# A two-layer decoder on 8 cores: the cross attentions rewritten, with turned projections, row tiles by heads and the interference folded into the keys

## What was changed

The projections of queries, keys (both layers) and of the first layer's values come out turned: the weights are stationary, so no rows are copied and turned. Scores use the 32 or 64 rows of one unit as a row tile, with two steps side by side (2 row by 2 column tiles), and no unit masks. In the first layer the interference of keys and of queries is folded into the keys, together with the four masks: `pair_mix` (4 matrices for each chunk), built by VectorE in three steps within the column attention from a row table that SP loads after the last scores. The first layer's keys are projected within the column attention in place of its dummy matmuls. Probabilities of the column attention are stored by heads. `attend` takes two steps at once, `output` is made in halves, the turned probabilities go to more banks and three buffers, and the last step's product is made on VectorE. Biases of three query chunks are added by ScalarE as Identity.

```diff
# ColumnAttention
+        self.mixing = mixing(ctx)                      # after the query and key weights: wk of the cross attention, 2 blocks
-                                   self.probT[rows, j, :].rearrange("p (n h) -> p h n", h=HEADS),
+                                   self.probT[rows, j, :].rearrange("p (h n) -> p h n", h=HEADS),
-            nc.scalar.copy(self.probT[:, 2 * q:2 * q + 2, :].rearrange("p j n -> p (j n)"), bank[:, self.TURNED, 0:2 * P]).then_inc(self.probT_done, 1)
+            nc.scalar.copy(self.probT[:, 2 * q:2 * q + 2, :].rearrange("p j (h n) -> p j h n", h=HEADS),
+                           bank[:, self.TURNED, 0:2 * P].rearrange("p (j n h) -> p j h n", j=2, h=HEADS)).then_inc(self.probT_done, 1)
+            if j == self.SETS.index(0):
+                pe.wait_ge(cross.kT_done, 1)
-        core.busy(pe, self.SCORES[1], 4)
+        cross.project_keys(pe, self.SCORES[1], range(1))
         average(1)
         turn_probs(2)
-        core.busy(pe, self.SCORES[2], 7)
+        cross.project_keys(pe, self.SCORES[1], range(1, KC))
         turn_probs(3)
# vector_softmax
-        for j in range(1, JS):
+        read_average(1)
+        cross.vector_keys(dve)
+        for j in range(2, JS):
# vector_values
+            if 2 <= g < 5:
+                self.mixing.large_step(dve, g - 2)
# CrossAttention
+    def project_turned(self, pe, out, blocks, c, source):
+        for k in range(KC):
+            self.core.stream.ready(pe, blocks[k // 2])
+            col = k % 2 * DM + c * P
+            mm = pe.matmul(out, self.core.stream.columns(blocks[k // 2], col, col + P), source[:, k, :], start=k == 0, stop=k == KC - 1, ...)
+    def mix_keys(self, pe, c):
+        pe.wait_ge(self.kT_done, self.once)
+        pe.wait_ge(self.mix_step, self.early.steps)
+        for m in range(4):
+            mm = pe.matmul(bank[:, self.MIXED[c], m * P:(m + 1) * P], self.early.pair_mix[:, c, m, :], self.KT[:, c, :], ...)
# scores(steps), for each i of 2
+                for w in steps:
+                    rows, _ = self.unit(w, i)
+                    for b in range(2):
+                        mm = pe.matmul(bank[b * SB:(b + 1) * SB, w % 4, i * 4 * SB:(i + 1) * 4 * SB],
+                                       self.QT[rows, c, b * SB:(b + 1) * SB], self.Kmask[rows, c, :, b * SB:(b + 1) * SB],
+                                       start=True, stop=True, skip_group_check=True, tile_position=(rows.start, b * SB))
# attend(*steps): for i, for b, for pair, for w in steps: one matmul of 64 columns in column tile r.start
# CrossAttention.tensor
+        query(0)
+        query(1)
         if self.mixed:
+            scores((0, 1))
+            query(2)
+            query(3)
+            pe.wait_ge(self.k_ready, 3)
+            scores((2, 3))
+            pe.wait_ge(self.q_ready_act, 3)
+            self.project_values(pe)
+            scores((4, 5))
+            pe.wait_ge(self.k_ready, KC)
+            turn_probs(0)
+            self.mix_values(pe)
+            turn_probs(1)
+            scores((6, 7))
+            ...
+            core.residual(pe, bank[:, 7, :], True)
+            turn_probs(2)
+            attend(0, 1)
+            turn_probs(3)
+            turn_probs(4)
+            attend(2, 3)
+            turn_probs(5)
+            turn_probs(6)
+            attend(4, 5)
+            output(0)
+            turn_probs(7)
+            attend(6, 7)
+        else:
+            scores((0, 1))
+            query(2)
+            query(3)
+            scores((2, 3))
+            ...
+            core.residual(pe, bank[:, 7, :], True)
+            core.busy(pe, 4, 8)
+            turn_probs(0)
+            turn_probs(1)
+            attend(0, 1)
+            turn_probs(2)
+            turn_probs(3)
+            output(0)
+            attend(2, 3)
+        output(1)
# CrossAttention.scalar
+        read_query(0)
+        if self.mixed:
+            self.scalar_mixed_keys(act, range(2, 3))
+        read_query(2)
+        if self.mixed:
+            self.scalar_mixed_keys(act, range(3, 4))
+        exponent(0)
+        read_query(3)
+        exponent(1)
+        exponent(2)
         for w in range(self.W):
+            if self.mixed and w + 3 < self.W:
+                exponent(w + 3)
             read_probT(w)
+            if w == 0 and self.mixed:
+                self.scalar_values(act)
+            if w == self.U:
+                read_output(0)
+        read_output(1)
# sync
+                stream.load(sp, attn0.rows[0] + RAW_SLOTS)
+                sp.wait_ge(attn0.scores_done, QUARTERS)
+                attn0.mixing.load(sp)                  # 1 MB and 0.25 MB, one row to all partitions
# tensor, after attn0
-                cross0.project_keys(pe)
-                cross0.project_values(pe, range(KC // 2))
+                for c in range(3):
+                    cross0.mix_keys(pe, c)
                 norm_a0.turn(pe)
-                cross0.project_values(pe, range(KC // 2, KC))
-                cross0.turn_keys(pe)
+                cross0.mix_keys(pe, 3)
                 norm_a0.ready(pe)
# scalar: the second layer's mask copies ahead of the norm's root
                 attn1.scalar(act, cross1)
+                cross1.scalar_keys(act)
                 norm_a1.root(act, ACT.Exp)
                 norm_a1.front(act)
-                cross1.scalar_keys(act)
# RowAttention.vector, group GROUPS - 2, after the low halves
+                cross.vector_keys(dve)
```

More of the change, by code:

```diff
@@ L702, in __init__ @@
+        self.first, self.chunk, self.past = (0, 0, 0) if mixed else (1, KC, 8)
+        self.once = self.first + 1
+        block = core.stream.block
+        keys = (self.k_done, self.chunk + KC)
+        self.wk = early.wk if mixed else [block(BLOCK, keys) for _ in range(2)]
+        self.wq_first = None
         if mixed:
-            self.inter, self.amp, self.same = small["inter"][:].rearrange("p (c j) -> p c j", c=KC), small["amp"], small["same"]
+            self.wv = None
         else:
-            self.v_bias = small["v_bias"]
@@ L711, in __init__ @@
[L711 to L717, removed]
@@ L719, in unit @@
[L719 to L723 removed]
+            self.wv = [block(KC * P, (self.v_done, self.once))]
+        self.wq = [block(BLOCK, (self.q_done, self.chunk + KC)) for _ in range(2)]
+        if mixed:
+            self.wv = [block(BLOCK, (self.v_done, self.once)) for _ in range(2)]
+        self.wo = [block(BLOCK, (self.out_done, 2 * self.first + i + 1)) for i in range(2)]
@@ new lines, in __init__, with turned_bank @@
+        self.last = (self.out_done, 2 * self.once)
+    def unit(self, w, i):
+        row = w % self.U * self.unit_rows
+        return slice(row, row + self.unit_rows), 2 * (w // self.U) + i
+    def turned_bank(self, w):
+        return w % 4 if w >= self.W - 4 else 4 + w % 2
+    def project_turned(self, pe, out, blocks, c, source):
+        for k in range(KC):
+            self.core.stream.ready(pe, blocks[k // 2])
+            col = k % 2 * DM + c * P
+            mm = pe.matmul(out, self.core.stream.columns(blocks[k // 2], col, col + P), source[:, k, :], start=k == 0, stop=k == KC - 1,
+                           skip_group_check=True)
+        return mm
@@ L811, in tensor @@
-        pe.wait_ge(self.k_ready, self.once)
-        pe.wait_ge(self.qT_done, self.once)
-        for w in range(3):
-            scores(w)
-            if w == 0 and self.mixed:
-                self.mix_values(pe)
-        for w in range(self.W):
-            if w + 3 < self.W:
-                scores(w + 3)
-            if w == 0:
-                core.busy(pe, 5, 12)
-            turn_probs(w)
-            if w > 0:
-                attend(w - 1)
-        attend(self.W - 1)
-        pe.wait_ge(self.q_ready, self.places + self.U)
@@ L880, in scalar, with read_query @@
         nc, core, bank, stream = self.nc, self.core, self.core.bank, self.core.stream
-        act.wait_ge(self.q_done, self.once)
-        nc.scalar.copy(self.q_rows[:], bank[:, 2, :]).then_inc(self.q_read, 1)
-        if self.mixed:
-            self.scalar_keys(act)
-            self.scalar_values(act)
+        def read_query(c):
+            act.wait_ge(self.q_done, self.chunk + c + 1)
+            nc.scalar.activation(self.QT[:, c, :], bank[:, self.QUERIES[c], 0:P], ACT.Identity, bias=self.biases[:, 2, c:c + 1]).then_inc(self.q_ready_act, 1)
@@ L967, in vector, with scored, top @@
-        for w in range(self.W + 1):
-            soften(w if w < self.W else None, w - 1 if w > 0 else None)
+        dve.wait_ge(self.q_done, self.chunk + 2)
+        nc.vector.tensor_scalar(self.QT[:, 1, :], bank[:, self.QUERIES[1], 0:P], self.biases[:, 2, 1:2], None, ALU.add).then_inc(self.q_ready_dve, 1)
+        def scored(w):
+            return bank[:, w % 4, :].rearrange("p (u k) -> p u k", u=8)
+        def top(w):
+            dve.wait_ge(self.scores_done, self.past + w + 1)
+            nc.vector.tensor_reduce(self.top[:, w % 4], scored(w), AX.X, ALU.max).then_inc(self.top_done, 1)
```

(13 more changed lines are left out.)

364 lines of the change are left out of this document (186 added, 178 removed).

## The program it belongs to

```
x = layernorm(x + L0_attn(x))         # attends along axis 0: 64 columns of 16 positions, 32 heads of 128, causal
x = layernorm(x + L0_xattn(x, ctx))   # 16 heads, 8 features, 4 superposed parts m
x = layernorm(x + L0_ffn(x))          # low-rank experts
x = layernorm(x + L1_attn(x))         # along axis 1: 64 tokens, 32 heads, 8 key groups, rotary, causal
x = layernorm(x + L1_xattn(x, ctx))   # 32 query heads of 16, 8 key heads
x = layernorm(x + L1_ffn(x))          # 16 routed experts

# L0_xattn; H=16 heads, dk=8, M=4, DM=512; column (h, d, m) of a projection is h*32 + d*4 + m
proj(x, W, b)  = (x @ W.T + b).reshape(b, s, H, dk, M)
interfere(y)   = y + 0.1*amp * einsum('bhsdi,hij->bhsdj', y, interference)
q, k, v        = interfere(proj(x)), interfere(proj(ctx)), interfere(proj(ctx))
scores         = einsum('bhqdm,bhkdm->bhqkm', q, k) / sqrt(dk)     # one softmax for each (h, m): 64 of them
out            = softmax_k(scores) applied to v ; out @ Wo.T + bo

# L1_xattn: Q = x@Wq+bq, K = ctx@Wk+bk, V = ctx@Wv+bv; 32 softmaxes of 64 x 64 for each sequence
```

## The kernel as it stood

| | us |
|---|---|
| median of 2 runs | 401.44 (391.61 and 411.27) |
| the profiled execution | 390.28 |
| its span, slowest core (core 1) | 388.4 |
| TensorE busy (matmuls) | 370.6 (95%) |
| VectorE, ScalarE, POOL busy | 174.3, 148.2, 39.8 |
| shares of the chain that ended last | TensorE 87%, VectorE 5%, ScalarE 4%, issue 2% |

### Its profile

One profiled execution on the slowest core, in us unless ns is written; L12 is line 12 of the kernel. 1 busy time (PEld: TensorE's weight loads), 2 busy tenths in 40 slices (PEclk: granted clock), 3 DMA queues, 4 the chain that ended last, 5 costly groups with the idle time before them and its releaser, 6 DMA issues.

```text
span 388.4 us, 5879 instructions; the slowest of 8 cores (383.9 to 388.4 us)
## 1 busy us (share of the span) xinstructions
PE 370.6 (95%) x2366; PEld 253.9 (65%) x2366; DVE 174.3 (45%) x335; ACT 148.2 (38%) x298; POOL 39.8 (10%) x42
## 2 busy tenths in 40 slices
PE   8999998999999999899999999999998799999994
PEld 8799986795656565667756566666676476544441
DVE  0144255456554442782442565544455362622222
ACT  1233332246435253454021365555665434211130
POOL 0000001000000011142100231122211040100000
PEclk9999999899999999999999999999999899999999
DMA  7999889133425779980356857888556401597600
GB/s 209 313 335 301 260 305 316 41 111 108 163 79 195 267 213 271 283 266 16 117 208 202 235 180 258 259 239 267 177 189 208 173 0 64 202 262 242 205 2 27
DMA packets 24250, 75.42 MB, mean 194 GB/s; under 512 B 4496, under 2 KB 5264, under 8 KB 23968
## 3 DMA queue, kind: packets, MB, share of 16 engines
q1 hardware_dynamic: 24224, 75.05, 61.2%
HBM read 74.78 MB, written 0.26 MB: 193 GB/s over the span
## 4 chain that ended last, share of the span: by engine, by line
PE 87%; DVE 5%; ACT 4%; issue 2%; POOL 1%; DVEq 0%; ACTq 0%; POOLq 0%
PE banks L154 25%; PE banks L355 7%; PE banks L438 7%; PE banks L45 6%; PE banks L46 5%; PE banks L47 5%; PE banks L1389 4%; PE banks L422 4%; PE banks L161 3%; PE banks L792 3%; PE banks L771 2%; PE banks L386 2%; PE banks L780 2%; PE banks L165 2%; PE banks L1115 1%
## 5 line engine op out<-in xcount | busy, mean ns | idle before, releaser
L154 PE MATMUL banks<-w_raw,xT 128*128 128x512 f32 (+2 forms) x240 | 89.6, 522 | 0.1
L154 PEld LDWEIGHTS banks<-w_raw,xT 128*128 128x128 f32 x240 | 43.4, 190 | 35.8 <-issue 32.8
L106 DVE TENSOR_TENSOR w_lo<-w_raw,w_hi 128x1024 fp32r<-128x1024 f32 (+1 forms) x36 | 42.4, 1208 | 23.2 <-ACT w_hi L101 23.2
L101 ACT CAST w_hi<-w_raw 128x1024 fp32r<-128x1024 f32 (+1 forms) x36 | 36.2, 1045 | 1.5 <-DMA w_raw<-in_weights_dram 1.5
L355 PEld LDWEIGHTS banks<-xT,w_raw 128*128 128x128 f32 x256 | 29.6, 192 | 0.9 <-issue 0.5
L355 PE MATMUL banks<-xT,w_raw 128*128 128x128 f32 x256 | 29.7, 275 | 0.0
L161 PEld LDWEIGHTS banks<-still 128*128 128x128 f32 x214 | 26.8, 202 | 3.3 <-issue 2.2
L161 PE MATMUL banks<-still 128*128 128x128 f32 x214 | 27.9, 287 | 1.1 <-DVE still L593 1.1
L438 PE MATMUL banks<-l0a_u,w_raw 128*128 128x512 f32 x64 | 28.7, 593 | 0.0
L438 PEld LDWEIGHTS banks<-l0a_u,w_raw 128*128 128x128 f32 x64 | 12.0, 189 | 13.1 <-issue 12.6
L979 POOL TENSOR_TENSOR x_prob<-x_prob,x_inv 128x512 f32<-128x512 f32 x12 | 12.5, 1042 | 36.2 <-DVE x_inv L965 36.2
(11 more groups left out here) (206 smaller groups left out, 574.8 us busy)
## 6 DMA issues: line engine op xcount, KB each, us to landing
w_raw<-in_weights_dram SPq DMA_DIRECT2D x125, 512.0 KB, 6.7
w_raw<-in_weights_dram SPq DMA_DIRECT2D x9, 256.0 KB, 5.7
f_b<-in_f_b_dram SPq DMA_DIRECT2D x2, 1152.0 KB, 11.5
l0a_xkT<-in_xkT_dram SPq DMA_DIRECT2D x4, 512.0 KB, 15.2
x_bo<-in_x_bo_dram SPq DMA_DIRECT2D x2, 256.0 KB, 10.2
xT<-in_xqT_dram SPq DMA_DIRECT2D x1, 256.0 KB, 3.2
x<-in_x_rows_dram SPq DMA_DIRECT2D x1, 256.0 KB, 19.8
ctx_raw<-in_ctxT_dram SPq DMA_DIRECT2D x1, 256.0 KB, 18.0
```

The lines of the kernel that those rows point to most:

```text
L101: self.nc.scalar.copy(self.w_hi[:, m % SPLIT_SLOTS, 0:w], self.raw[:, n % RAW_SLOTS, 0:w]).then_inc(self.hi_done, 1)
L106: dve.tensor_tensor(self.w_lo[:, m % SPLIT_SLOTS, 0:w], self.raw[:, n % RAW_SLOTS, 0:w], self.w_hi[:, m % SPLIT_SLOTS, 0:w].bitcast(F32), ...
L154: mm = pe.matmul(out, x[:, k, :], self.stream.columns(blocks[k // per_block], col, col + n), start=start and k == 0, stop=stop and k == KC ...
```

## On the chip

The kernel now needs 4.7% less time.

| | us |
|---|---|
| median of the runs (before 400.30) | 372.64 |
| ratio of after to before, 95% interval | 0.953 (0.951 to 0.956) |
| the profiled execution (before 390.28) | 371.93 |
| its span, slowest core (core 2) | 370.0 |
| spans of the 8 cores | 368.4 to 370.0 |

What follows compares the result with a forecast made beforehand. TensorE's in-order queue and its waits bound the kernel, until VectorE paces the softmax. 390.28 - 4.5 - 10.3 + 0.7 - 7.2 + 1.1 = 370 us, range 364 to 383.

Steps and rivals of the forecast that it cites:

- Averages: Column attention: contiguous read makes averages cheaper, six at 1.2 us instead of 1.82, key chunks added: -4.5 us.
- First cross attention: First layer: first maximum 10.1 us earlier, then VectorE paces at 1.98 us a step; -10.3 us in all.
- The size that the Trainium skill spoke for: Attends: overhead per matmul keeps a pair at 1.7 us instead of 0.85; total time 3.7 us above the forecast.
- the early output delays turn 7 by about 2: First cross attention's tail: early output takes 1.7 us off the end, delays turn 7 about 2; tail no shorter.
- Row attention: Ahead of the second cross attention: key bias before group 7's maximum +0.6, turned keys +0.1: +0.7 us.
- Second cross attention: Second layer: earlier first maximum, steps at 1.98 us, end at 320.0 against 327.30: -7.2 us, before the clock's +1.1.
- Clock: Second cross attention's scores: some 3 us ran at 1.2 GHz before; +1.1 us added back for TensorE idling after the change.
- rival C: Both cross attentions: TensorE idles enough between softmax steps to run at 1.2 GHz through both tails: 382 us; chance 0.12.
- A: Column attention: averages bound by four row tiles' writing, stay at 1.82 us, key work on top: 376 us; chance 0.17.
- E: Cross attentions: every change between row tiles drains TensorE by 0.16 us, nothing overlaps: 408 us, slower; chance 0.04.
- B: Cross attentions: tiles don't overlap further, scores 1.8 and attends 1.7 us a pair: 377 us; chance 0.12.
- D: Whole kernel: gain eaten elsewhere by table loads, weights or instructions arriving late: 384 to 391 us; chance 0.05.

Runs made afterwards that it cites:

- the two runs above: Kernel before with only the averages' read made contiguous: 399.52 us against 402.81; kernel after with the strided read put back: averages to values 20.66 us instead of 15.96.
- the second profile: The kernel after, unchanged, profiled again beside three other runs: 371.69 us.
- the two kernels with dummies and outputs by chunk: Kernel after with output in two pieces, key bias and low half behind the maximum, and dummies: 0.947 of before; with value copies spread and turn 3 earlier too: 0.954.
- the kernel kept busy: Kernel after with zero-adding dummy matmuls in TensorE's idle gaps of the first cross attention and row attention: 35.5 to 35.6 and 110.8 to 112.9 us.
- The kernel with spread copies and 14 dummies in one gap: Kernel after with ScalarE's four value copies placed behind three copies of turned probabilities, and 14 dummy matmuls ahead of the first attend: 0.955 of before.

## Afterwards

### Why the prediction was right, and where its steps were not

The time, 370 forecast and 372 measured, and its sign came mostly from the mechanisms that were forecast, but every part brought less than its term, and two coincidences hide some of that between the slowest cores.

- **Where luck helped.** The column attention shows -4.7 there, close to the -4.5, but 1.88 us of it is a stop of TensorE on core 1 of the kernel before, in which it waits for nothing shown (chain of that core):

```profile
66.86 1.88 issue
```

  Core 2 after has no such stop. The cores without one, 3 and 7 before (138.8 and 138.3 us) and 0, 1 and 2 after (135.7, 135.7 and 136.8), lie 2.5 apart, near the -3.6 and +0.9 below. In the second cross attention -6.5 stands beside the -6.1 forecast with the clock because two misses cancel: the stage's steps took 0.9 longer and its clock didn't fall.

- **Averages.** The cause (the read with a step) is shown by the two runs above, at 395 and 270 ns a record; the Trainium skill's rule (Advanced Engine Details and Errata, Memory Cachelines), two hits in a 16-byte line for full speed, agrees with it. The term was mis-sized: with the key chunks -3.6 instead of -4.5. "Two sets of banks let copies follow each other, about 1.2 us each" left out that average, copy and two waits follow each other in one set: 1.30, six times. The first two averages took 1.10 and 1.17 instead of 0.85, the change of tiling included. VectorE's three steps of mixing took 2.35, 2.49 and 2.28 us and stayed hidden, as forecast.
- **An effect that the sum didn't have.** Three-part products in the column attention are slower in the kernel after and in those made from it (records, core 3, before and after):

```profile
L45 PE MATMUL banks<-l0a_qT_hi,w_hi x28: 389/389/476, 21.8 to 58.2; 128*128 128x512 f32 x28
...
L45 PE MATMUL banks<-l0a_qT_hi,w_hi x28: 395/396/479, 22.0 to 58.9; 128*128 128x512 f32 x28
```

  A group of queries takes 6.37 us instead of 6.31 and a group of values and output 6.23 instead of 6.17: some 0.9 us over 15 groups. The kernel before with the contiguous read alone has 6.31. Shapes and order are the same in both; where the tiles lie in SBUF is one thing that differs, but no run tries it, and the cause stays open.
- **First cross attention.** First maximum 7.2 us after the norm's first step (7.1 forecast), pitch 1.98: right. It is the largest term, and it is read from the queue and the chain: no run takes apart what the turned projections, the folded interference and the missing masks are worth each. The end came at 35.5 instead of 35.0: the two outputs of four records take 1.91 and 2.00, not 1.71, and an attend pair 1.09, not 0.85. The size that the Trainium skill spoke for (TensorEngine Tiling, Instruction Overhead), 1.7, is what an attend pair takes when its tiles don't alternate (1.78 to 1.90); with 64 columns over two tiles it is 1.1, so the measurement decides for tiling here. That the early output delays turn 7 by about 2 us was forecast; by chunks it gives 1.3 back.
- **Row attention.** +0.8 where no clock fell (110.1 to 110.9 in the second profile; 111.1 in the first): the bias in VectorE's chain, forecast with +0.7 in all. Right, and cheap to undo, together with the low half that stood there before the change too.
- **Second cross attention.** The stage was to last 23.1 us (from the norm's step at 296.9 to 320.0) and lasts 24.0: -5.1 against the cores before without a fall. The 0.9 is in part again the two outputs (1.98 and 2.00 instead of 1.71), the rest the first maximum, 7.2 instead of 6.9 us after the norm's step.
- **Clock.** +1.1 was the right size at the wrong place. No core's clock fell in the second cross attention; core 2 lost 1.5 in the row attention, ahead of it, and four cores 1.2 in the first cross attention, which is a part of rival C.
- **Rivals.** A and E are refuted by the durations (270 ns; 1.1 us a pair). B's times didn't come (1.0 to 1.1 us a pair instead of 1.8 and 1.7), but that tiles overlap is shown for the attends alone. D: there are 11 table loads (1.28 us each) in both profiles, so Identity adds none, as the Trainium skill's page ScalarE: Activation LUTs (Table sets) has it.

### What to carry to other kernels

Compare the durations of like matmuls by line: a moving operand read with a step was worth 4.7 us for one view and one copy. A gain found this way ends where the next engine's copy and the two waits of its bank set begin, so sum that loop, not the copy alone. Once softmax paces and TensorE has room, the order in its queue is worth more than its work: give an early output as pieces that fit the waits of what follows, and put on VectorE the step that the chain waits for ahead of those that it doesn't.

### What the runs showed of the hardware

- The clock may fall to 1.2 GHz on some cores and not on others with the same instructions: in the kernel after, in the row attention, on 7 and 5 of 8 cores in two profiles. A gap of 1.9 us ahead of the first attend was followed by a fall on 4 of 8 cores in one profile of that kernel and on none in the other. 3.55 us without a matmul brought the clock down on 8 of 8; dummies in the gap kept it at 2.4 GHz on all six cores that came to it at that clock.
- TensorE stopped for 0.6 to 4.9 us within the last attend of the first cross attention in the two kernels with dummies and outputs by chunk, each time after record 28 (six cores). In the kernel kept busy two cores stop for 0.2 and 0.9 in the first attend, both after record 29. So the place is fixed in the program and the length isn't. Without added matmuls no core stops in the attends, but core 3 of the kernel after stops for 0.62 at 173.8 us, among the norm's dummies. A stop of 0 to 1.9 us stands in the scores of the column attention, at 67 to 69 us, in both kernels, and still with the dummies (1.38 on core 5). The kernel with spread copies and 14 dummies in one gap has no such stop on any core, so added matmuls go with the stop and aren't shown to bring it; what TensorE waits for isn't shown either.
- Eight score matmuls of 32 rows and 256 columns take 1.0 to 1.1 us whether neighbours lie in four tiles or two; four of 128 rows took 1.0. Why isn't settled.
